# Key parts stored once and read in whole rows, early weights on two queues, other PSUM banks for the joint projections

**Profile.** One profiled execution on the slowest core, in us unless ns is written; L12 is line 12 of the kernel. 1 busy time (PEld: TensorE's weight loads), 2 busy tenths in 40 slices (PEclk: granted clock), 3 DMA queues, 4 the chain that ended last, 5 costly groups with the idle time before them and its releaser, 6 DMA issues.

```text
span 111.5 us, 3602 instructions; the slowest of 8 cores (109.5 to 111.5 us)
## 1 busy us (share of the span) xinstructions
PE 97.4 (87%) x1439; PEld 62.8 (56%) x1439; DVE 75.3 (67%) x179; ACT 65.3 (59%) x108; POOL 42.2 (38%) x122
## 2 busy tenths in 40 slices
PE   6989999999886897797998998699979989989940
PEld 2367667877542643373756875335656556666620
DVE  4007958335765989999984164687897999855361
ACT  2316040634442279986989883554863999999400
POOL 7995019990237631420523011213145331630021
PEclk9999999999999999999999999959999999999996
DMA  2599833005991087700000000000000000000001
GB/s 68 116 243 258 253 119 107 0 19 175 230 243 53 6 282 156 113 25 6 0 6 0 0 6 0 0 0 0 6 0 0 6 3 0 6 6 0 0 6 47
DMA packets 6212, 7.14 MB, mean 64 GB/s; under 512 B 738, under 2 KB 5618, under 8 KB 6132
## 3 DMA queue, kind: packets, MB, share of 16 engines
q1 hardware_dynamic: 5872, 6.84, 23.9%
q10 hardware_dynamic: 292, 0.08, 0.3%
q0 software_dynamic: 32, 0.00, 0.0%
HBM read 5.19 MB, written 1.70 MB: 62 GB/s over the span
## 4 chain that ended last, share of the span: by engine, by line
PE 67%; issue 10%; ACT 10%; DVE 7%; POOL 2%; POOLq 1%; DVEq 0%; ACTq 0%
PE ps L425 12%; PE ps L516 11%; PE ps L467 8%; PE ps L490 5%; PE ps L484 4%; PE ps L454 4%; ACT probs L719 3%; DVE negmax L806 3%; PE ps L651 3%; PE ps L433 2%; ACT qst L725 2%; PE ps L606 2%; PE ps L582 2%; PE ps L569 2%; PE ps L597 2%
## 5 line engine op out<-in xcount | busy, mean ns | idle before, releaser
L806 DVE TENSOR_REDUCE negmax<-ps 128x2 f32<-128x1024 f32 (+1 forms) x40 | 38.2, 1006 | 4.4 <-PE ps L467 4.0
L719 ACT ACTIVATE probs<-ps 128x1024 f32<-128x1024 f32 x36 | 35.2, 1025 | 8.9 <-PE ps L484 6.9
L516 PE MATMUL ps<-probs,vp 128*32 128x128 f32 (+1 forms) x640 | 19.5, 265 | 0.0
L425 PE MATMUL ps<-idle 128*128 128x512 bf16 x49 | 17.3, 430 | 2.6 <-ACT probs L719 1.3
L516 PEld LDWEIGHTS ps<-probs,vp 128*32 128x32 f32 x640 | 15.0, 109 | 3.1 <-DVE negmax L806 0.5
L1030 POOL TENSOR_TENSOR rs<-ms,minushalf 128x1 f32<-128x1 f32 x8 | 4.5, 558 | 27.7 <-DVE ms L882 19.9
L425 PEld LDWEIGHTS ps<-idle 128*128 128x128 bf16 x49 | 4.8, 107 | 9.8 <-issue 4.1
L725 ACT CAST qst<-ps 3x256 bf16<-3x256 f32 x16 | 5.7, 359 | 3.3 <-PE ps L582 3.2
L467 PE MATMUL ps<-kstC,qst 64*128 64x512 bf16 x32 | 6.8, 422 | 0.9 <-ACT qst L744 0.9
L467 PE MATMUL ps<-kstB,qst 64*128 64x512 bf16 x32 | 6.0, 382 | 1.4 <-ACT kr L715 1.1
L490 PE MATMUL ps<-qst,kstB 64*128 64x128 bf16 x128 | 6.0, 218 | 1.4 <-ACT probs L719 0.7
(11 more groups left out here) (139 smaller groups left out, 169.9 us busy)
## 6 DMA issues: line engine op xcount, KB each, us to landing
rows<-in_vectors_dram SPq DMA_DIRECT2D x1, 640.0 KB, 10.0
feed<-in_feed_dram SPq DMA_DIRECT2D x1, 512.0 KB, 7.9
sel<-in_c_sel_dram SPq DMA_DIRECT2D x1, 384.0 KB, 7.3
cross<-in_cross_dram SPq DMA_DIRECT2D x1, 384.0 KB, 10.7
k_parts_B<-ks SPq DMA_DIRECT2D x1, 384.0 KB, 4.9
kstB<-k_parts_B SPq DMA_DIRECT2D x2, 192.0 KB
k_parts_C<-ks SPq DMA_DIRECT2D x1, 384.0 KB, 3.0
kstC<-k_parts_C SPq DMA_DIRECT2D x2, 192.0 KB
```

The lines of the kernel that those rows point to most:

```text
L425: nc.tensor.matmul(dst.rearrange("p (a b) -> p a b", b=P), idle[:, :], idle[:, :].rearrange("p (o b) -> p o b", o=1).to_broadcast([P, 4, P ...
L516: mm = nc.tensor.matmul(dst[32 * j:32 * j + 32, at:at + n], vp[i][:, 2 * t + c if s == "A" else c, 4 * quad + j, :], probs[t][:, src:src + ...
L719: ins = nc.scalar.activation(probs[t][:, n * 1024:(n + 1) * 1024].rearrange("p (g n) -> p g n", g=2), src, ACT.Exp, scale=SCALE)
L806: return nc.vector.tensor_reduce(dst, src, AX.X, ALU.max, negate=True)
```

**Old kernel.**

| what | value |
|---|---|
| time, median of 3 runs | 113.97 us (113.02 to 114.63) |
| the profiled execution's own time | 113.3 us |
| span of the slowest core in the profile (core 4) | 111.5 us |
| spans of cores 0 to 7 | 110.0, 111.3, 109.7, 110.2, 111.5, 109.8, 109.5, 110.2 us |
| busy: TensorE, VectorE, ScalarE, GpSimd | 97.4, 75.3, 65.3, 42.2 us |
| DMA moved | 7.14 MB in 6212 packets, 5618 of them under 2 KB |
| chain that ended last, share by engine | PE 67%, issue 10%, ACT 10%, DVE 7%, POOL 2% |

**Task.**

```python
# layer 0, per batch element
mask = (j <= i) & (i - j < 64)
x = layernorm(x + mha(x, x, mask, bias=slopes * (j - i)), g1, be1)     # stage A
x = layernorm(x + mha(x, ctx, None, None), g2, be2)                    # stage B
x = layernorm(x + gelu(x @ w1 + b1) @ w2 + b2, g3, be3)
# layer 1
Q = rmsnorm(x, g_q) @ Wq;  K, V = rmsnorm(ctx, g_c) @ (Wk, Wv)
x = rmsnorm(x + softmax(Q K^T * 8**-0.5) V @ Wo, g_out)                # stage C
```

**Patch.**

- The DRAM tensor for a key part holds the part once, laid out as (group and d, slot, key), where it held it `count` times. It is read back `count` times, by a broadcast of the source; one row of kst is now one contiguous 8 KB piece of DRAM (LOCAL * 512 keys in bf16), and was eight pieces of 1 KB. The order of rows in the stack changes, and the selection matrix `sel` that stacks the queries follows.
- `early1` and `early_v` are issued on ScalarE's queue, between `slopes` and `cols`, and no longer on SyncE's.
- KQA fills banks 2 and 3 (before 0 and 1), vA bank 0 (before 2), CTB bank 1 (before 0).

```diff
-LW XTA0@0+12 XTA1@1+1 KQA@01 vA@2 CN CTB@0 XA0.0@31 XA0.1@20 KB@4 ...
+LW XTA0@0+12 XTA1@1+1 KQA@23 vA@0 CN CTB@1 XA0.0@31 XA0.1@20 KB@4 ...
...
-        kd = {s: [nc.dram_tensor(f"k_parts_{s}{part}", [P, count, KEYS[s]], BF16).ap()
-                  for part, count in enumerate(PAIRS)] for s in "BC"}
+        kd = {s: [nc.dram_tensor(f"k_parts_{s}{part}", [2 * DH, LOCAL, KEYS[s]], BF16).ap()
+                  for part in range(len(PAIRS))] for s in "BC"}
...
-            for n in range(2):
-                sp.dma_start(early_parts[n], a[f"early{n}"]).then_inc(early_loaded[n], 16)
+            sp.dma_start(early_parts[0], a["early0"]).then_inc(early_loaded[0], 16)
             sp.dma_start(marks[:, :], a["c_marks"]).then_inc(marks_loaded, 16)
-            sp.dma_start(early_v[:, :], a["early_v"]).then_inc(early_v_loaded, 16)
...
-                    sp.dma_start(kd[s][part], ks[:, part:part + 1, 0:n].to_broadcast([P, count, n])
+                    sp.dma_start(kd[s][part].rearrange("x s k -> s x k"), ks[:, part, 0:n]
                                  ).then_inc(k_stored[s][part], 16)
...
-                        sp.dma_start(kst[s][rows_in(g, first, first + DH * count), :, :],
-                                     kd[s][part].rearrange("(s g d) n k -> g (d n) s k", g=2, d=DH)[g]
-                                     ).then_inc(k_stacked[s], 16)
+                        one = kd[s][part].rearrange("(g o d) s k -> g o d (s k)", g=2, d=DH)[g]
+                        sp.dma_start(kst[s][rows_in(g, first, first + DH * count), :, :].rearrange("p s k -> p (s k)"),
+                                     one.to_broadcast([count, DH, LOCAL * n])).then_inc(k_stacked[s], 16)
...
             act.dma_start(slopes[:, :], a["slopes"]).then_inc(slopes_loaded, 16)
+            act.dma_start(early_parts[1], a["early1"]).then_inc(early_loaded[1], 16)
+            act.dma_start(early_v[:, :], a["early_v"]).then_inc(early_v_loaded, 16)
             act.dma_start(cols[:, :], a["cols"]).then_inc(cols_loaded, 16)
...
-                sel[row, slot, q_part, HALF * g + ROW_X + DH * first + count * d + q_part] = 1.0
+                sel[row, slot, q_part, HALF * g + ROW_X + DH * (first + q_part) + d] = 1.0
```

More of the change, by code:

```diff
@@ L64 @@
 ORDER = """
-LW XTA0@0+12 XTA1@1+1 KQA@01 vA@2 CN CTB@0 XA0.0@31 XA0.1@20 KB@4 XA1.1@31 MA0@0 xA1.0@45 SA0.1@12 SA0.0@67 MA1@1
+LW XTA0@0+12 XTA1@1+1 KQA@23 vA@0 CN CTB@1 XA0.0@31 XA0.1@20 KB@4 XA1.1@31 MA0@0 xA1.0@45 SA0.1@12 SA0.0@67 MA1@1
 PA0.2@2 PA0.3 rA0.1 PA0.0@6 PA0.1 SA1.0@12 rA0.0 DA0.0@6 DA0.1@7 SA1.1@45 wA0@7 OA0@1+1 NA0 PA1.0@4 PA1.1 RA1.0
```

**Outcome.** The edit cost 8.7% of the run time.

The kernel became slower: 124.47 us (median of 10, 123.18 to 125.8) against 114.66 for the kernel before in the same rounds, a ratio of 1.0865, 95% interval 1.0789 to 1.0941. The forecast was 112.9. The profiled execution took 123.58 us, with spans of 119.5 to 121.7 us on the eight cores against 109.5 to 111.5. Some executions of these kernels run longer, with one or more cores at a lower granted clock; the ratios leave them out, and of the profiled execution of the whole change with eight outermost, in which one core took 127.5 us at a mean granted clock of 0.846, only the other seven cores are read.

A forecast was written before the change was run, and what follows sets the result against it. The start and the slowest cores' wait for the first stacked keys were to decide: 111.5 - 1.1 + 0.15 = 110.5 on core 4; taken off the measured 113.97, about 112.9 us, 8 in 10 between 111.8 and 114.1.

The forecast's parts named there:

- The keys land at least 1 us sooner: Cross attention's stacked keys: halved stores, 8 KB pieces and earlier last weights remove waits of 1.12 and 1.25 us.
- The forecast's own way to the other side: Keys' load: large pieces spread unevenly over 16 DMA engines, 2 us longer, about 115.5 us; slower overall had chance 0.05.
- The wait for the first stack of keys as what the slowest cores lose: First matmul on cross attention's stacked keys: 1.12 us idle on core 4, 1.25 on core 1, the two slowest.
- the second stack is read late enough to gain nothing: Second stack of cross attention keys: read long after it has landed, so it gives nothing.
- The start: Joint projections to first window masks: 0.40 us wait goes, a wait for the context copy comes, about 0.15 us later.
- GpSimd was to get the last weights sooner: Before the key parts are made: two loads leave SyncE's queue, so the last weights land sooner; no separate size given.
- The forecast's own terms: Whole kernel: 1.1 us less from the keys' wait, 0.15 us more at the start, off 113.97, about 112.9.

The follow-up runs named there:

- the whole change with eight outermost: The changed kernel with the eight values of d outermost in the keys' read-back, copies behind them; four executions took 116.32, 116.85, 124.06 and 129.38 us.
- the key part alone: The kernel before with only the new key storage, 8 KB read-back and matching selection matrix, copies outermost; 124.17 us, ratio 1.108.

**Why the prediction was wrong.**

**The cause of the outcome.** The load that reads a key part back was written as a broadcast with the copies as its outermost dimension, 3, 2 or 1 of them, and by the shares seen in these runs a load is carried by about as many DMA engines as that dimension has values, where that is 2, 3, 4 or 8. In the last 8 us of the load the busy share of the 16 engines was 0.20 and 0.18, then 0.14 and 0.12: about three engines, then two, at 24 to 26 GB/s each. Before, it was 0.81 to 1.06 while the keys and what followed them were loaded. On the slowest core of each profile the 768 KB of stacked keys, sent for from 25.4 us on before and from 25.8 us on after, were there at 43.6 us instead of by 34.2, and TensorE waited 8.3 us for them, in the middle of the path that sets the end. With the key part alone the kernel took 124.17 us, 1.108 times the kernel before (1.091 to 1.125); with the key part taken out of the change the ratio was 0.9992 (0.9929 to 1.0055, on three executions). Putting the eight values of d outermost instead of the copies, with the same pieces, bytes and repeated reads, brought the key part alone from 124.17 down to 117.1 us, a ratio of 1.043; what is left of the loss, about 4%, stays open.

| values outermost in the loads of the three parts | first matmul on the keys, median of the cores read | time |
|---|---|---|
| 3, 2, 8 (of the third part there is one copy, so the eight values of d are outermost) | 42.1 us | 124.17 us |
| 4, 4, 4, in twice as many loads | 39.9 us | 121.8 us, one run |
| 8, 8, 8 | 35.8 us | 117.1 us |
| 24, 16, 8 rows, 1 KB pieces (before) | 34.2 us | 113.18 us in the same rounds |

(The row with 4, 4, 4 has the whole change, those with 3, 2, 8 and with 8, 8, 8 the key part alone; in the row with 4, 4, 4 part of the delay can come from sending for twelve loads instead of six. d is the index within a head's width of 8.) The Trainium skill states this in DMA: Bandwidth & Descriptors, section Rules for kernel authors: an outermost dimension of size c under 16, with a leading broadcast of c copies as the example, keeps the whole transfer on at most c engines. The trace agrees, as far as a mean share can show it: 3.2 to 2.9 and then 2.2 to 1.9 engines' worth for 3 and 2 copies, and 4.0 to 4.3 for an outermost 4, the bytes of other transfers counted in.

**"The keys land at least 1 us sooner": the step that failed.** The forecast took halved stores and pieces of 8 KB instead of 1 KB for a faster load. The stores were halved: all bytes written, the result among them, fell from 1.70 to 0.92 MB. But the matmul that waits for the load came 7.5 to 10.1 us later on the eight cores. The prediction worked with bytes and pieces and, where it thought of the spread at all, took it to be over 16 engines; it was over about three and two. The two rows that looked favourable, fewer bytes and fewer packets, say nothing on that; the share of busy engines does.

**The forecast's own way to the other side.** It named large pieces spread unevenly over 16 engines, at 2 us more and 115.5 us. The place was right, the mechanism was not: the pieces were not spread unevenly over 16 engines, 640 of the 768 KB were in loads with three and two copies outermost, and went to about three and two engines. With the eight values of d outermost the same large pieces are there 6.3 us sooner (42.1 - 35.8).

**The wait for the first stack of keys as what the slowest cores lose.** This held in part. It was a wait for the load already before: cores 3 and 5 name the load, for 0.69 and 0.81 us, the copy named on the two slowest cores (1.12 and 1.25 us) empties a bank that the step does not fill, and this wait is what grew. But it is not what made core 4 the slowest before. Core 4 reached the first matmul on the second stack of keys at 72.06 us, and core 0, which had no wait for the first stack, at 71.99. Then core 4's granted clock was 0.53 and 0.62 in the four microseconds up to 76, core 0's 1.00, and the spans were 111.5 and 110.0 us. So the wait only brought core 4 level with a core that did not wait; what set it apart was the clock in that execution, which the change did not aim at. That the second stack is read late enough to gain nothing held even for the slow load: in the kernel after, TensorE's wait of that kind is at the first stack alone.

**The start.** The forecast was that other banks take away a wait of 0.40 us ahead of the joint projections and bring a new one, for ScalarE's copy of the transposed context, ahead of the first window masks. Here the mechanism was right: the 0.40 us are gone and the new wait is there. From the second transpose of x to the first mask core 5 needs 11.68 - 6.38 = 5.30 us, and 10.36 - 5.24 = 5.12 before: 0.18 us more, where 0.15 was forecast. (The times cannot show so little: the change without its key part has an interval of 0.9929 to 1.0055.) On some cores it went otherwise than forecast: on core 6 the context's rows, sent for 0.95 us sooner, came later, and TensorE waited 1.52 us for them, as it did for 1.59 and 1.63 us on cores 2 and 4:

```profile
11.28 0.63 PE L543 MATMUL ps<-ident,cin 128*128 128x128 f32 x4 [1.52 <-DMA cin<-in_ctx_dram]
```

From issue to landing this load took 8.6 us on core 6 and 5.9 on the same core before; over the eight cores it was 6.4 to 8.8 and 5.0 to 7.3. Why is open; no run separates the order of the loads from the second queue. On core 6 TensorE still waited 8.32 us for the keys after that, so nothing of it can be seen in the time.

**GpSimd was to get the last weights sooner, as two loads ahead of them left SyncE's queue.** It did not. On core 6 they were sent for at 4.55 instead of 5.50 us and took 11.8 instead of 9.9 us, so that GpSimd starts on them at 16.56 and did at 15.63 before; the medians of the eight cores are 16.2 and 15.9. From 6.1 to 12.2 us the DMA engines are busy for 90% or more, with 252 and 305 GB/s in two slices of the profile. The loads that left the queue moved in the same stretch, from ScalarE's; that this is why nothing was gained is a reading, and no run tests it.

**The sum.** The forecast's own terms, 1.1 us less and 0.15 us more, take 113.97 to 113.0 and not to 112.9, which is nothing beside the miss. In the profiles core 6 goes from 109.5 to 121.7 us, 12.2 us. Its first matmul on the keys goes from 33.54 to 43.64, 10.1 us; the rest of the span from 109.5 - 33.54 = 76.0 to 121.7 - 43.64 = 78.1, 2.1 us. The second term is read as the granted clock, below.

**What to carry to other kernels.**

For each transfer that a change rewrites, look at the outermost dimension of both sides before counting its bytes: put a dimension with many values there, and a broadcast's copies behind it. In a profile, a transfer that takes long at a low busy share of the DMA engines, while each busy engine moves no less than elsewhere (24 to 26 GB/s here, 14 to 17 before), is one that too few engines carry. Fewer bytes and larger pieces are then no help.

**What the runs showed of the hardware that was not expected.**

An idle TensorE pays twice. On core 6 of the kernel after, TensorE did nothing from 35.3 to 43.6 us; the granted clock, 1.00 up to 38, was 0.50 (1.2 of 2.4 GHz) from 40 to 48 and 0.78 in the next stretch, so that it also did the first work on the keys at half speed:

```profile
44.00:48.00 4.00, 3.64 (x12) 0.88 (x11) 2.90 (x3) 0.27 (x1) 0.00 (x0) 0.50 0.04 8
48.00:50.00 2.00, 2.00 (x11) 1.36 (x10) 1.08 (x3) 0.37 (x1) 0.78 (x4) 0.78 0.49 144
```

Core 4 of the same execution shows the price. It had run its self attention at 0.50, after a wait of 1.63 us for the context's rows, was back at a high clock by then, and came to the keys at 44.23 without a wait for them (0.39 us for the two matmuls, where core 6 took 0.61). From there it needs 120.1 - 44.23 = 75.9 us to its end, as core 6 did before, and core 6 now 78.1. On the seven cores that waited, the stretch from there to the end is now 77.7 to 78.4 us; before it was 75.8 to 76.0 on all cores but core 4, whose clock fell once more later on (77.3). The 2 us or so are thus read as what the slow clock took after the wait.
